# A transformer-and-scan block on eight cores: sums in PSUM, statistics and one tap moved, the mixer's first rows by feature halves, the last output on two queues

## The diff under test

- `threshold`: the two columns of partial sums are added in PSUM by two one-column products that accumulate, for both weight matrices. VectorE's reduction goes, and what read its result reads PSUM.
- The first ternary block is made in two halves, and `hidden(0, 0)` waits for each half. `hidden(0, 3)` stands ahead of the second sum on TensorE.
- `stats(2)` stands ahead of `hidden(1, 3)` on VectorE.
- The first half's rows for the mixer are transposed by feature halves into two PSUM banks and copied by two ScalarE instructions, and the products of the first half wait for the feature half that they read.
- The second tap of the first block stands ahead of `normed(3)` on VectorE; Exp stands ahead of Relu on ScalarE.
- The second half of the output leaves in two transfers of one row tile: one issued by ScalarE, the last by SyncE.

The diff, without the declarations of semaphores and without most of the unchanged lines:

```diff
@@ -151,6 +151,7 @@
...
         ps_cb, ps_bT, ps_o = ps_c[:, 0:P], ps_c[:, P:2 * P], ps_c[:, 2 * P:2 * P + DM]
+        ps_rows = [ps_n[:, 0:HALF], ps_s[:, 0:HALF]]
         ps_tot, ps_colsum, ps_dt = ps_c, ps_y[:, 0:DM], ps_c[:, 0:HALF]
@@ -246,6 +247,10 @@
...
             return decayT[:, at:at + HEADS]
+
+        def turned_before(u):
+
+            return u - (u > 2)
@@ -261,10 +266,11 @@
...
             sp.dma_start(tail_sb[:, :], tail).then_inc(l_tail, 16)
-            for h in range(2):
-                sp.wait_ge(s_x, TILES + (h + 1) * HT)
-                sp.dma_start(out[:, h * HT * DM:(h + 1) * HT * DM], flat(x3)[:, h * HT * DM:(h + 1) * HT * DM]).then_inc(s_out, 16)
-            sp.wait_ge(s_out, 16 * 2)
+            sp.wait_ge(s_x, TILES + HT)
+            sp.dma_start(out[:, 0:HT * DM], flat(x3)[:, 0:HT * DM]).then_inc(s_out, 16)
+            sp.wait_ge(s_x, 2 * TILES)
+            sp.dma_start(out[:, (TILES - 1) * DM:TILES * DM], flat(x3)[:, (TILES - 1) * DM:TILES * DM]).then_inc(s_out, 16)
+            sp.wait_ge(s_out, 16 * 3)
@@ -387,11 +393,17 @@
...
-                act.wait_ge(s_xT, u + 1)
+                act.wait_ge(s_xT, turned_before(u) + 1)
                 h = u % 2
...
                 nc.scalar.activation(dst[:, :, part], halves(rows_bank(u)), ACT.Copy).then_inc(s_xhi, 1)
+
+            def high_of_first_rows():
+
+                for k in range(KX):
+                    act.wait_ge(s_turn, k + 1)
+                    nc.scalar.activation(xm[:, k, 0:HALF], ps_rows[k], ACT.Copy).then_inc(s_rows, 1)
@@ -464,7 +476,7 @@
...
             nc.scalar.activation(a_log_sb[:, :], a_log_sb[:, :], ACT.Exp).then_inc(s_expa, 1)
-            high(2)
+            high_of_first_rows()
@@ -527,9 +539,9 @@
...
             nc.scalar.activation(dt_abs[:, :], ps_dt, ACT.Abs, bias=dt_bias_sb[:, 0:1]).then_inc(s_dta, 1)
+            act.wait_ge(s_dta, 1)
+            nc.scalar.activation(dt_exp[:, :], dt_abs[:, :], ACT.Exp, scale=-1.0).then_inc(s_dte, 1)
             nc.scalar.activation(dt_pos[:, :], ps_dt, ACT.Relu, bias=dt_bias_sb[:, 0:1]).then_inc(s_dta, 1)
-            act.wait_ge(s_dta, 2)
-            nc.scalar.activation(dt_exp[:, :], dt_abs[:, :], ACT.Exp, scale=-1.0).then_inc(s_dte, 1)
             tap(0, 1)
@@ -594,6 +606,8 @@
...
             top(3, 3)
+            act.wait_ge(s_x, 2 * TILES - 1)
+            act.dma_start(out[:, HT * DM:(TILES - 1) * DM], flat(x3)[:, HT * DM:(TILES - 1) * DM]).then_inc(s_out, 16)
@@ -646,7 +660,10 @@
...
                 dve.wait_ge(s_rstd, u + 1)
-                since(dve, s_xT, u - 1)
+                if u == 4:
+                    dve.wait_ge(s_turn, KX)
+                else:
+                    since(dve, s_xT, turned_before(u - 1))
                 for e in range(HT):
@@ -654,7 +671,7 @@
...
                 part = slice(h * HALF, (h + 1) * HALF)
-                dve.wait_ge(s_xhi, u + 1)
+                dve.wait_ge(s_xhi, turned_before(u) + 1)
                 nc.vector.tensor_tensor(xlo[stage][:, :, part], halves(rows_bank(u)), xhi[stage][:, :, part], ALU.subtract).then_inc(s_xlo, 1)
@@ -696,7 +713,7 @@
...
                 if r >= 4:
-                    dve.wait_ge(s_out, 16 * 2)
+                    dve.wait_ge(s_out, 16 * 3)
                 for e in range(HT):
@@ -713,13 +730,11 @@
...
-            def threshold(s, tot, red, thr, at):
+            def threshold(s, tot, thr, at):
                 dve.wait_ge(tot, 1)
-                nc.vector.tensor_reduce(s[:, 0:1], ps_tot[:, at:at + 2], axis=AX.X, op=ALU.add).then_inc(red, 1)
-                dve.wait_ge(red, 1)
                 half = 0.5 / (DM * HID)
-                nc.vector.tensor_scalar(s[:, 1:2], s[:, 0:1], half, FFN_EPS / 2, ALU.mult, ALU.add).then_inc(thr, 1)
+                nc.vector.tensor_scalar(s[:, 1:2], ps_tot[:, at:at + 1], half, FFN_EPS / 2, ALU.mult, ALU.add).then_inc(thr, 1)
                 dve.wait_ge(thr, 1)
@@ -734,18 +749,19 @@
...
             magnitude(w_fc_mag[:, 1, :], w_fc_raw[:, 1, :], fc_abs[:, 1:2], s_abs)
-            threshold(fc_s, s_tot, s_red, s_thr, 0)
-
-            def fc_ternary(j):
-
-                cols = slice(2 * j * P, 2 * (j + 1) * P)
+            threshold(fc_s, s_tot, s_thr, 0)
+
+            def fc_ternary(j, b=None):
+
+                cols = slice(2 * j * P, 2 * (j + 1) * P) if b is None else slice((2 * j + b) * P, (2 * j + b + 1) * P)
                 dve.wait_ge(s_sign, j + 1)
...
-            fc_ternary(0)
-            nc.vector.tensor_scalar(fc_scale, fc_s[:, 0:1], 1.0 / (DM * HID * XSCALE), None, ALU.mult).then_inc(s_fcs, 1)
-            nc.vector.tensor_scalar(fc_s[:, 5:6], fc_s[:, 0:1], 1.0 / (DM * HID), LEAST, ALU.mult, ALU.max).then_inc(s_fcs, 1)
+            fc_ternary(0, 0)
+            fc_ternary(0, 1)
+            nc.vector.tensor_scalar(fc_scale, ps_tot[:, 0:1], 1.0 / (DM * HID * XSCALE), None, ALU.mult).then_inc(s_fcs, 1)
+            nc.vector.tensor_scalar(fc_s[:, 5:6], ps_tot[:, 0:1], 1.0 / (DM * HID), LEAST, ALU.mult, ALU.max).then_inc(s_fcs, 1)
             fc_ternary(1)
@@ -759,10 +775,10 @@
...
             nc.vector.scalar_tensor_tensor(g_square, fc_s[:, 6:7], 1.0 / (GTOP * GTOP * HID), fc_s[:, 6:7], ALU.mult, ALU.mult).then_inc(s_fcs, 1)
-            threshold(proj_s, s_tot2, s_red2, s_thr2, 4)
+            threshold(proj_s, s_tot2, s_thr2, 4)
             dve.wait_ge(s_fcs, 7)
-            nc.vector.tensor_scalar(proj_s[:, 3:4], proj_s[:, 0:1], 0.5 / (DM * HID), None, ALU.mult).then_inc(s_thr2, 1)
+            nc.vector.tensor_scalar(proj_s[:, 3:4], ps_tot[:, 4:5], 0.5 / (DM * HID), None, ALU.mult).then_inc(s_thr2, 1)
@@ -785,21 +801,16 @@
...
             added(0)
+            stats(2)
             hidden(1, 3)
-            stats(2)
             normed(2)
...
             added(1)
-            stats(3)
-            dve.wait_ge(s_expa, 1)
-            nc.vector.tensor_scalar(neg_a[:, :], a_log_sb, -1.0, None, ALU.mult).then_inc(s_prep, 1)
-            normed(3)
-
-            def taps(i, h):
+            def taps(i, h, first_tap=1, last_tap=TAPS - 1):
                 m = XBC_ORDER[i]
-                for d in range(1, TAPS):
+                for d in range(first_tap, last_tap + 1):
                     if d == 1:
@@ -809,8 +820,13 @@
...
+            stats(3)
             dve.wait_ge(l_tail, 16)
-            taps(0, 0)
+            dve.wait_ge(s_expa, 1)
+            nc.vector.tensor_scalar(neg_a[:, :], a_log_sb, -1.0, None, ALU.mult).then_inc(s_prep, 1)
+            taps(0, 0, 1, 1)
+            normed(3)
+            taps(0, 0, 2)
             taps(3, 0)
@@ -818,6 +834,7 @@
...
             dve.wait_ge(s_dts, 1)
+            dve.wait_ge(s_dta, 2)
             nc.vector.tensor_tensor(dt_sum[:, :], dt_pos[:, :], dt_fix[:, :], ALU.subtract).then_inc(s_dts, 1)
@@ -1002,12 +1019,24 @@
...
         def _(pe):
+            def turn_first_rows():
+
+                pe.wait_ge(s_xn, HT * 3)
+                pe.wait_ge(s_gelu, 2 * PAIRS)
+                pe.wait_ge(s_x, HT)
+                for k in range(KX):
+                    for e in range(HT):
+                        last = nc.tensor.transpose(ps_rows[k][:, e * P:(e + 1) * P], xn[:, e, k * P:(k + 1) * P], ident_sb[:, :])
+                    last.then_inc(s_turn, 1)
+
             def turn_rows(u):
...
                     since(pe, s_xlo, splits(u))
+                if u == 3:
+                    pe.wait_ge(s_rows, KX)
                 if u == 4:
-                    pe.wait_ge(s_xhi, 4)
+                    pe.wait_ge(s_xhi, 3)
                     pe.wait_ge(s_y, TILES - 1)
@@ -1021,7 +1050,7 @@
...
                 if r == 0:
-                    pe.wait_ge(s_tern_fc, j + 1)
+                    pe.wait_ge(s_tern_fc, j + 2 if j else 1)
                 if r == 2:
@@ -1033,6 +1062,8 @@
...
                     cols = slice((2 * j + b) * P, (2 * j + b + 1) * P)
+                    if r == 0 and j == 0 and b == 1:
+                        pe.wait_ge(s_tern_fc, 2)
                     for k in range(KX):
@@ -1098,14 +1129,18 @@
...
             pe.wait_ge(s_abs, 2)
-            nc.tensor.matmul(ps_tot[:, 0:2], ones_sb[:, :], fc_abs[:, :], start=True, stop=True).then_inc(s_tot, 1)
+            for k in range(2):
+                last = nc.tensor.matmul(ps_tot[:, 0:1], ones_sb[:, :], fc_abs[:, k:k + 1], start=(k == 0), stop=(k == 1))
+            last.then_inc(s_tot, 1)
             warm(4)
...
             hidden(0, 2)
+            hidden(0, 3)
             pe.wait_ge(s_abs2, 2)
-            nc.tensor.matmul(ps_tot[:, 4:6], ones_sb[:, :], proj_abs[:, :], start=True, stop=True).then_inc(s_tot2, 1)
-            hidden(0, 3)
+            for k in range(2):
+                last = nc.tensor.matmul(ps_tot[:, 4:5], ones_sb[:, :], proj_abs[:, k:k + 1], start=(k == 0), stop=(k == 1))
+            last.then_inc(s_tot2, 1)
             hidden(1, 0)
@@ -1124,13 +1159,13 @@
...
             project(1, 3)
-            turn_rows(2)
+            turn_first_rows()
...
```

(13 more changed lines are left out.)

## The program it belongs to

```python
x = L0_attn_u                                   # 8 sequences, 512 tokens, 256 features
x = x + 0.5 * ffn(layernorm(x), w_fc, w_proj)   # same weights in both places
x = x + mixer(layernorm(x))                     # chunked state-space scan
x = x + 0.5 * ffn(layernorm(x), w_fc, w_proj)

def bitlinear(x, w):                            # ffn: bitlinear, exact GELU, bitlinear
    gamma = mean(abs(w))                        # one sum over the whole matrix
    w_hat = sign(round(w / (gamma + 1e-6))) * gamma
    return layer_norm(x) @ w_hat.T
...
def mixer(u):
    z, xBC, dt_raw = split(u @ in_proj_w.T)
    xBC = silu(causal_conv_4_taps(xBC) + conv_b)
    x, B, C = split(xBC)
    dt = softplus(dt_raw + dt_bias)
    y = chunked_scan(x, dt, -exp(A_log), B, C) + x * D
    yg = y * silu(z)
    return (yg * rsqrt(mean(yg * yg) + eps) * norm_weight) @ out_proj_w.T
```

## Baseline

| what | value |
|---|---|
| time, median of 3 runs | 109.52 us (109.47 to 109.8) |
| the profiled execution's own time | 110.3 us |
| its span on the slowest core | 108.4 us |
| spans of the 8 cores | 106.5 to 108.4 us |
| TensorE matmuls, busy | 93.9 us (87%) |
| VectorE, busy | 81.3 us (75%) |
| ScalarE, busy | 64.7 us (60%) |
| GpSimd, busy | 34.6 us (32%) |
| first ternary block on VectorE, 128x512 | 0.75 us, from 12.43 us |

### Profiler output for the unedited kernel

How to read it: one execution, slowest core, us unless ns; L and a number is a source line. 1 busy time by engine, 2 the same in 40 slices (tenths; PEclk the granted TensorE clock), 3 DMA queues, 4 the chain that set the end, 5 groups by cost and what they waited for, 6 DMA issues and landing times. The chain is left out here.

```text
span 108.4 us, 2123 instructions; the slowest of 8 cores (106.5 to 108.4 us)
## 1 busy us (share of the span) xinstructions
PE 93.9 (87%) x769; PEld 60.1 (55%) x769; DVE 81.3 (75%) x209; ACT 64.7 (60%) x125; POOL 34.6 (32%) x49
## 2 busy tenths in 40 slices
PE   5976699999976999999989999997999999999200
PEld 2323278778745867844544352863658767786100
DVE  0586798968969699899899788689665675298920
ACT  4414999995962857899993771234019942973000
POOL 2050000003022260048599859954502040020200
PEclk9999999999999999999999999999999999999955
DMA  3989999100000000000000000000000000000230
GB/s 86 262 254 307 309 339 299 43 0 3 9 0 0 0 6 0 0 0 0 0 0 0 0 0 0 0 9 3 0 0 0 0 6 0 0 6 3 99 101 12
DMA packets 1167, 5.84 MB, mean 54 GB/s; under 512 B 128, under 2 KB 128, under 8 KB 640
## 3 DMA queue, kind: packets, MB, share of 16 engines
q1 hardware_dynamic: 1152, 5.66, 17.2%
HBM read 5.13 MB, written 0.52 MB: 52 GB/s over the span
## 5 line engine op out<-in xcount | busy, mean ns | idle before, releaser
L664 DVE SCALAR_TENSOR_TENSOR gates<-g,fc_s,gates 128x512 f16<-128x512 f32 x16 | 11.7, 748 | 5.2 <-ACT gates L410 5.2
L286 POOL TENSOR_TENSOR g_rstd<-g_eps,neg_half 128x2 f32<-128x2 f32 x4 | 3.2, 800 | 34.1 <-DVE g_eps L689 34.1
L1037 PE MATMUL ps_a<-xhi,w_fc_tern 128*128 128x256 f16 x52 | 11.9, 273 | 0.6 <-DVE w_fc_tern L743 0.4
L1039 PE MATMUL ps_a<-xlo,w_fc_tern 128*128 128x256 f16 x52 | 11.8, 273 | 0.0
L400 ACT ACTIVATE g<-ps_a,fc_s 128x512 f32<-128x512 f32 x13 | 8.7, 675 | 5.0 <-PE ps_a L1039 5.0
L410 ACT ACTIVATE gates<-g,fc_s 128x512 f16<-128x512 f32 x16 | 11.4, 719 | 0.4
L1083 PE MATMUL ps_q<-ones_f 128*128 128x512 f16 x27 | 8.2, 438 | 2.3 <-POOL w_proj_tern L275 1.3
L281 POOL TENSOR_TENSOR xrstd<-xvar,neg_half 128x2 f32<-128x2 f32 x6 | 4.7, 782 | 14.5 <-DVE xvar L639 14.5
L1071 PE MATMUL ps_p<-w_proj_tern,gates 128*128 128x257 f16 x64 | 8.5, 276 | 0.0
L1071 PE MATMUL ps_q<-w_proj_tern,gates 128*128 128x257 f16 x64 | 8.5, 275 | 0.0
L1269 PE MATMUL ps_c<-tail_sb,ygT 128*128 128x256 f32 x32 | 8.1, 392 | 0.0
(11 more groups left out here) (195 smaller groups left out, 228.4 us busy)
## 6 DMA issues: line engine op xcount, KB each, us to landing
w_in_raw<-in_w_in SPq DMA_DIRECT2D x1, 1344.0 KB, 14.7
tail_sb<-in_tail SPq DMA_DIRECT2D x1, 1042.0 KB, 17.4
w_fc_raw<-in_w_fc SPq DMA_DIRECT2D x1, 1024.0 KB, 8.7
w_proj_raw<-in_w_proj SPq DMA_DIRECT2D x1, 1024.0 KB, 11.3
out<-x SPq DMA_DIRECT2D x2, 256.0 KB, 3.9
front_sb<-in_front SPq DMA_DIRECT2D x1, 320.0 KB, 3.3
front_sb<-in_front SPq DMA_DIRECT2D x1, 256.0 KB, 3.5
```

The lines of the kernel that those rows point to most:

```text
L286: nc.gpsimd.tensor_tensor(g_rstd[:, r % 2, :], g_eps[:, r % 2, :], neg_half[:, :], ALU.pow).then_inc(s_grs, 1)
L664: nc.vector.scalar_tensor_tensor(pair_view(glo, r, j), halves(g[:, i % 3, :]), g_scale, pair_view(ghi, r, j), ALU.mult, ALU.subtract).then ...
L1037: nc.tensor.matmul(bank[:, b * HALF:(b + 1) * HALF], w_fc_tern[:, k, cols], xhi[STAGE[u]][:, k, tok], start=(k == 0), stop=False)
L1039: last = nc.tensor.matmul(bank[:, b * HALF:(b + 1) * HALF], w_fc_tern[:, k, cols], xlo[STAGE[u]][:, k, tok], start=False, stop=(k == KX - 1))
```

## Expected

TensorE was 87% busy and VectorE 75%, but the prediction took the chain hopping between engines, with TensorE idle, as the bound where the change acts. Sum: 109.5 - 1.1 - 0.3 = 108.1 us, range 107.3 to 109.1.

## On the chip

Run time went up by 0.99%.

The change made the kernel slower: 110.57 us (median of 4 runs) beside 109.54 us, ratio 1.0099, 95% interval 1.0054 to 1.0145. Measured again with more runs, both on one chip, it was 110.53 us beside 109.88 us, ratio 1.0065 (1.0034 to 1.0096). Some runs were slow, with cores at a lower granted clock; medians, ratios and spans leave them out, and one profile, that of the second half stored whole by ScalarE, is of such a run. In these later runs the span of a core was a mean 107.62 us beside 107.24 us, that of the slowest core 108.71 us beside 108.00 us.

The account below looks back on a forecast made before the run.

Parts of the forecast that it names:

- the 1.1 us forecast for it: Head and mixer entry: the gain carried through the mixer, after some is lost in its waits; 1.1 us.
- 128 KB behind the last row tile is worth perhaps 0.3 us: End: 256 KB took 3.9 us to land; a last transfer of 128 KB saves perhaps 0.3 us, most being latency.
- the store on a second queue starts late and lands after the old one: End: part of the strongest way to a slower kernel, about 110.0 us; slower was given 0.05.
- a last projection held back by more than 0.7 us: Mixer entry, same slower case: residue behind the statistics stalls the last projection over 0.7 us, VectorE pacing the mixer throughout.
- about 0.5 us sooner: Head: no reduction or hand-over, and TensorE starts on half a ternary block; about 0.5 us, some 0.2 given back.
- 0.7 us for projections and weight sum: Behind the head: projections, in TensorE's own queue, and so the weight sum, expected 0.7 us sooner.
- Putting statistics ahead of the residue lets the residue run under GpSimd's power: Mixer entry: rows come early, but the residue holds the last projection; transposes start about 0.85 us sooner, not 1.4.
- From the transposes to the first mixer product by feature halves: Mixer entry: the time from the transposes' start to the first mixer product falls from 1.43 to about 0.9 us.
- The first product should start 1.3 to 1.4 us sooner: Mixer entry: the first mixer product's expected gain, 1.3 to 1.4 us.
- the mesh of waits: Mixer: taken as a dense mesh of waits that loses some of the gain, so 1.1 us was carried through.
- The tap moved into VectorE's wait: Mixer entry: the tap fills VectorE's 0.75 us wait, saving up to 0.5 us more only where VectorE sets the pace.

## Looking back

### Why the prediction was wrong

The forecast was 108.1 us, faster; the kernel became slower by 0.65% to 1.0%. The main cause is at the end: cutting the last 256 KB of the output into two transfers of 128 KB makes the core finish later, because the code that VectorE's queue fetches for its jump over an untaken branch then comes later, and it ends last. With that branch left out on all engines, the same cut cost nothing (108.37 us cut, 108.45 us whole); with the branch it took 110.53 us cut and 109.61 us whole, on the same two queues. The rest of the change, with the store as before, took 109.38 us beside 109.53: of the 1.1 us forecast for it nothing that can be measured was left, because the second half's rows, which set the pace of the mixer, came 0.04 us later and not sooner.

- **"128 KB behind the last row tile is worth perhaps 0.3 us."** This is the step that turned the sign. The size was right for the transfer alone: without the branch the time from the last add to the end of the span fell by 0.24 us (2.90 to 2.66). I took SyncE's transfer for the only thing behind the last add. VectorE's queue took 3.08 us from its last add to its end before the change, 0.2 us less than SyncE's; the cut pushed it to 3.47 us. Nor did the last transfer land sooner while code was fetched: a median of 3.1 us before and after. The chain of waits shows no step behind the last add, so this rival was not in it; the queue's own instructions show it.
- **Its rival, "the store on a second queue starts late and lands after the old one"**, named the right place with the wrong mechanism: the second queue with an uncut transfer was free (ratio 0.9993), three transfers on one queue were not (1.0069). Its other condition, a last projection held back by more than 0.7 us, came true (0.80 us later, a wait of 1.00 us for the residue) and cost nothing behind it.
- **Head, "about 0.5 us sooner" less 0.2, and 0.7 us for projections and weight sum.** Measured 0.23 and 0.27 us. The 0.7 is also not the sum of its terms: 0.5 less 0.2, with the wait of 0.23, is 0.53, and with the 0.38 of the sum itself 0.91. The reduction that went (0.19 us with its hand-over) came back as 0.22 us, in the sum of four instructions; and with the fourth hidden product ahead, the second sum starts 0.48 us later and the first projections gain only what the head gained.
- **"Putting statistics ahead of the residue lets the residue run under GpSimd's power", 0.85 us.** Measured: the transposes start 0.04 us later than before. With the statistics put back behind the residue they start 0.11 us later still, so the order is worth 0.1 us. The wait of 0.79 us for the rows became one of 1.00 us for the residue, and the power took 1.12 us, not 0.69, under the residue. And ahead of its first subtraction of the mean VectorE lost 0.41 us in a stall that stands in no row of before, more than the head's whole 0.27 us.
- **From the transposes to the first mixer product by feature halves, 1.43 to about 0.9 us.** Nearly right: 1.00 us.
- **"The first product should start 1.3 to 1.4 us sooner", 1.1 us of it carried.** It started 0.40 us sooner, and none was carried. This was the larger error in size: the second half's rows set the product for dt (28.40 and 28.44 us after the first sum), and from there to the decays' transposes it is 9.73 us in both kernels. These rows come 5.99 us behind the first half's on VectorE's own queue in both kernels; neither the first product nor the last projection moves them. I saw the mesh of waits and took a share off, where I should have followed one chain.
- **The tap moved into VectorE's wait, "up to 0.5 more, but only where VectorE sets the pace".** VectorE's softplus work starts 0.48 us sooner, but TensorE set the pace there, as the condition left open.

On the stretched power the Trainium skill, SBUF — State Buffer, "Who interferes with whom", says that a VectorE instruction with two inputs in SBUF contends with a GpSimd instruction that reads SBUF. The residue has two such inputs, and the trace agrees: the power took 1.12 us overlapped and 0.69 us with the statistics put back behind the residue.

On the jump the Trainium skill, Runtime: NRT & Kernel Launch, "Instruction fetch mechanics", says that a taken branch whose target is outside the window held by the engine forces a DMA fetch before execution goes on. The trace agrees: code packets on q8 and q14 during the last transfer with the branch, none without.

Left open: why the cut made the slowest core's span 0.7 to 0.8 us longer in the changed kernel and 0.3 us when put alone into the kernel before, where the ratio's interval holds 1; the means over the cores of the time behind the last add grow by only 0.1 to 0.5 us. The jumps were left out on all engines together, so VectorE's share is not measured by itself. Nor is it separated whether the code packet waits for the output's packets one by one or for their number: the cut doubles them from 144 to 288 for the same bytes. What stops VectorE ahead of its first subtraction of the mean is not known either.

### What to carry to other kernels

Before shortening what seems to end a kernel, list the end of every queue: where two are within 0.2 us, the shorter one is the next bound, and a jump over code at the end is work, 3.1 us of it on VectorE's queue here, that competes with the last store for the DMA engines. When an instruction is moved ahead of another on one engine, look up who waits for the one that is moved back; here one wait of 0.8 us was swapped for one of 1.0. A gain at a stage's first half is carried on only if the second half's inputs move too; here the first product came 0.40 us sooner and the second half's rows 0.04 us later.

### What the hardware showed unexpectedly

- A branch that is not taken cost about 1 us of 109.5: without it, on all engines, the kernel took 108.37 to 108.45 us.
- 128 KB behind another 128 KB took medians of 3.06 to 3.44 us to land with code packets about, 256 KB at once 3.07 to 3.10 us; without them 2.24 and 2.48 us.
- A sum over partitions accumulated from two one-column products takes 0.22 us longer to release its reader than one product of two columns, more than the 0.19 us that the reduction on VectorE took.
- VectorE stood still for 0.40 to 0.45 us ahead of the first subtraction of the mean, on all 8 cores of every kernel with the changed head, and on none with the old one, whose instructions are otherwise in the same order there. In these kernels a code packet on q8 starts 14.0 to 14.2 us after the first sum and one on q14 at 15.6 to 15.7 us; in those without the stall q14's comes first, at 14.1 us, and q8's at 15.9 us (medians). That this is the cause was not tested.
